# Attention and FFN block with decay: the Wv.Wo projection as three float32r products, the queries' decay moved to GpSimd, states summed from PSUM

### What is the reference?

```python
x = ...                                     # (B, T, E) = (8, 512, 128), N_blk = 4 blocks of T_BLK = 128
xn = layernorm(x)
# attention with decay (DECAY = 0.99)
v = xn @ Wv * (1.0 - DECAY)
k = sigmoid(xn @ Wk + bk)
q = sigmoid(xn @ Wq + bq)
a = einsum('bntd,bnsd->bnts', q, k) * decays          # decays[i, j] = tril(DECAY ** (i - j))
y = einsum('bnts,bnsv->bntv', a, v)
kv_blk = einsum('bntd,bntv->bndv', k, v * decays[T_BLK - 1, :, None])
kv2 = concatenate([zeros_like(kv_blk[:, :1]), kv_blk[:, :-1]], axis=1)
kv = einsum('nm,bmdv->bndv', block_decays, kv2)       # tril(DECAY * (DECAY ** T_BLK) ** (bi - bj))
y2 = einsum('bntd,bndv->bntv', q, kv) * decays[:, :1]
attention = (y + y2).reshape(B, T, Dv) @ Wo
# gated FFN, int32 weights times 1/127, HIDDEN = 384
h = silu(xn @ wg.T) * (xn @ wu.T)
out = x + attention + h @ wd.T
```

### Which lines change?

- `wvo` is rounded to `wvo_hi` on ACT, and `wvo_lo` is what is left, made on VectorE; z is copied from PSUM as `z_hi` by ACT and its rest `z_lo` is made by VectorE. The projection is three float32r matmuls in the place of one float32 matmul.
- The decay with the place in the block is taken off z and put on the queries: the sigmoid writes `q_sig`, and POOL multiplies it into `qT`, for the first sequence behind its work on the FFN weights.
- ACT copies only the first key-value product; VectorE sums the following states with the products read from PSUM. The factor of a block goes into the constant `k_fall`.
- ACT rounds the third FFN chunk (`round_h(b, 2)`) ahead of the queries' sigmoid and not behind it.

Semaphores are declared to match (left out).

```diff
...
+        wvo_hi = sb("wvo_hi", [P, P], F32R)
+        wvo_lo = sb("wvo_lo", [P, P], F32R)
...
+        q_sig = sb2("q_sig", [P, T])
...
-        kv = sb("kv", [P, LB, P])
-        state = sb("state", [P, LB - 1, P])
-        z = sb("z", [P, T])
+        state = sb("state", [P, LB, P])
+        z_hi = sb("z_hi", [P, T], F32R)
+        z_lo = sb("z_lo", [P, T], F32R)
...
                 nc.gpsimd.tensor_tensor(h_lo[:, c], h[:, c], h_hi[:, c].bitcast(F32),
                                         ALU.subtract).then_inc(h_lo_ready[c], 1)

+            def decayed_q(b):
+                pool.wait_ge(q_sig_ready, b + 1)
+                pool.wait_ge(decay_loaded, 16)
+                nc.gpsimd.tensor_tensor(qT[b % 2][:].rearrange("p (n t) -> p n t", n=NB),
+                                        q_sig[b % 2][:].rearrange("p (n t) -> p n t", n=NB),
+                                        rise, ALU.mult).then_inc(q_ready, 1)
+
             def low_ffn(m):
                 pool.wait_ge(ffn_hi_ready, m + 1)
                 pool.wait_ge(ffn_f_ready, m + 1)
...
             rsqrt_var(0)
             for m in range(3):
                 low_ffn(m)
+            decayed_q(0)
             for b in range(B):
                 if b + 1 < B:
                     rsqrt_var(b + 1)
...
                 if b < B - 1:
                     low_h(b, 1)
                     low_h(b, 2)
+                    decayed_q(b + 1)

         @block.scalar
         def _(act):
...

             def sigmoid_q(b):
                 act.wait_ge(q_psum_ready, b + 1)
-                nc.scalar.activation(qT[b % 2][:], ps_q[:], ACT.Sigmoid, bias=bq_c).then_inc(q_ready, 1)
+                nc.scalar.activation(q_sig[b % 2][:], ps_q[:], ACT.Sigmoid, bias=bq_c).then_inc(q_sig_ready, 1)

             def sigmoid_k(b):
                 act.wait_ge(k_psum_ready, b + 1)
...
                 nc.scalar.activation(k_tok[:].rearrange("p n e -> p (n e)"), ps_t[:, 0:LB * P], ACT.Copy,
                                      scale=k_fall).then_inc(k_tok_ready, 1)

-            def copy_kv(b):
+            def first_state(b):
                 act.wait_ge(kv_psum_ready, b + 1)
-                nc.scalar.mul(kv[:].rearrange("p n e -> p (n e)"), ps_a[:, 0:LB * P], BLOCK_DECAY).then_inc(kv_ready, 1)
+                nc.scalar.copy(state[:, 0], ps_a[:, 0:P]).then_inc(first_state_ready, 1)
+
+            def high_z(b):
+                act.wait_ge(z_psum_ready, b + 1)
+                nc.scalar.copy(z_hi[:], ps_z[:]).then_inc(z_hi_ready, 1)

             def high_ffn(m):
                 act.wait_ge(ffn_loaded[m], 16)
...
             float_ffn(2)
             act.wait_ge(vo_psum_ready, 1)
             nc.scalar.mul(wvo[:], ps_o[:, 0:P], 1.0 - DECAY).then_inc(wvo_ready, 1)
+            act.wait_ge(wvo_ready, 1)
+            nc.scalar.copy(wvo_hi[:], wvo[:]).then_inc(wvo_hi_ready, 1)
             sigmoid_q(0)
             sigmoid_k(0)
             act.wait_ge(decay_loaded, 16)
...
                 if b + 1 < B:
                     copy_xT(b + 1)
                 round_h(b, 1)
-                copy_kv(b)
+                first_state(b)
+                round_h(b, 2)
                 if b + 1 < B:
                     sigmoid_q(b + 1)
-                round_h(b, 2)
-                if b + 1 < B:
                     sigmoid_k(b + 1)
+                high_z(b)

         @block.vector
         def _(dve):
...
                 nc.vector.tensor_tensor(att[:], ps_a[:].rearrange("p (n t) -> p n t", n=NB), mask,
                                         ALU.mult).then_inc(att_ready, 1)

-            def sum_state(b):
-                dve.wait_ge(kv_ready, b + 1)
-                nc.vector.scalar_tensor_tensor(state[:, 0], kv[:, 0], BLOCK_DECAY, kv[:, 1],
-                                               ALU.mult, ALU.add).then_inc(state_ready, 1)
-                dve.wait_ge(state_ready, b * (LB - 1) + 1)
-                nc.vector.scalar_tensor_tensor(state[:, 1], state[:, 0], BLOCK_DECAY, kv[:, 2],
-                                               ALU.mult, ALU.add).then_inc(state_ready, 1)
-
-            def scale_z(b):
-                dve.wait_ge(z_psum_ready, b + 1)
-                nc.vector.tensor_tensor(z[:].rearrange("p (n t) -> p n t", n=NB),
-                                        ps_z[:].rearrange("p (n t) -> p n t", n=NB), rise, ALU.mult).then_inc(z_ready, 1)
+            def next_states(b):
+                dve.wait_ge(first_state_ready, b + 1)
+                for n in range(1, LB):
+                    if n > 1:
+                        dve.wait_ge(state_ready, b * (LB - 1) + n - 1)
+                    nc.vector.scalar_tensor_tensor(state[:, n], state[:, n - 1], BLOCK_DECAY, ps_a[:, n * P:(n + 1) * P],
+                                                   ALU.mult, ALU.add).then_inc(state_ready, 1)
+
+            def low_z(b):
+                dve.wait_ge(z_hi_ready, b + 1)
+                nc.vector.tensor_tensor(z_lo[:], ps_z[:], z_hi[:].bitcast(F32), ALU.subtract).then_inc(z_lo_ready, 1)

             def low_h(b, c):
                 dve.wait_ge(h_hi_ready, b * NH + c + 1)
...
             subtract_xT(0)
             norm_stats(1)
             norm_aggregate(1)
+            dve.wait_ge(wvo_hi_ready, 1)
+            nc.vector.tensor_tensor(wvo_lo[:], wvo[:], wvo_hi[:].bitcast(F32), ALU.subtract).then_inc(wvo_lo_ready, 1)
             dve.wait_ge(decay_loaded, 16)
             for b in range(B):
                 silu(b, 0)
...
                 else:
                     low_h(b, 1)
                 gated(b, 2)
-                sum_state(b)
+                next_states(b)
                 if b + 2 < B:
                     norm_stats(b + 2)
                     norm_aggregate(b + 2)
                 if b == B - 1:
                     low_h(b, 2)
-                scale_z(b)
+                low_z(b)
             for i, cols in enumerate(HALVES):
                 residual(B - 1, out_bank[i], cols, B + i)

...
                         weight_product(bank, 2, c, h_hi[:, c, cols], h_lo[:, c, cols], cols, start=start, stop=False)

                 def project(b, parts):
-                    pe.wait_ge(z_ready, b + 1)
+                    pe.wait_ge(z_hi_ready, b + 1)
                     for bank, cols in parts:
-                        nc.tensor.matmul(bank[:, cols], wvo[:], z[:, cols], start=False, stop=True).then_inc(out_psum_ready, 1)
+                        nc.tensor.matmul(bank[:, cols], wvo_lo[:], z_hi[:, cols], start=False, stop=False)
+                        nc.tensor.matmul(bank[:, cols], wvo_hi[:], z_hi[:, cols], start=False, stop=False)
+                        pe.wait_ge(z_lo_ready, b + 1)
+                        nc.tensor.matmul(bank[:, cols], wvo_hi[:], z_lo[:, cols], start=False, stop=True).then_inc(out_psum_ready, 1)

                 query_keys_by_low(0)
                 pe.wait_ge(ffn_hi_ready, 3)
                 if with_lo:
                     pe.wait_ge(ffn_lo_ready, 3)
-                pe.wait_ge(wvo_ready, 1)
+                pe.wait_ge(wvo_hi_ready, 1)
+                pe.wait_ge(wvo_lo_ready, 1)
                 for b in range(B):
                     p, last = b % 2, b == B - 1
                     if b > 0:
...
                         keys(b + 1)
                     for n in range(LB):
                         if n == 0:
-                            pe.wait_ge(kv_ready, b + 1)
+                            pe.wait_ge(first_state_ready, b + 1)
                         else:
                             pe.wait_ge(state_ready, b * (LB - 1) + n)
-                        mm = nc.tensor.matmul(ps_z[:, part(n + 1)], kv[:, 0] if n == 0 else state[:, n - 1],
-                                              qT[p][:, part(n + 1)], start=False, stop=(n == LB - 1))
+                        mm = nc.tensor.matmul(ps_z[:, part(n + 1)], state[:, n], qT[p][:, part(n + 1)], start=False, stop=(n == LB - 1))
                     mm.then_inc(z_psum_ready, 1)
                     down(b, 1, out_parts(b))
                 for part_of_out in out_parts(B - 1):
...
     place = np.arange(P, dtype=np.float64)
     seen = place[:, None] <= place[None, :]
     fall = DECAY ** -place[:, None]
-    decay = np.concatenate([seen * fall, np.broadcast_to(DECAY ** place, (P, P)), fall], axis=1).astype(np.float32)
+    decay = np.concatenate([seen * fall, np.broadcast_to(DECAY ** place, (P, P)), BLOCK_DECAY * fall], axis=1).astype(np.float32)
     arrays = {"x_tok": x_tok, "x_feat": x_feat, "qk_w": qk_w, "vo_w": vo_w, "ffn_w": ffn_w, "decay": decay}
     arrays = {k: np.ascontiguousarray(a) for k, a in arrays.items()}

```

More of the change, by code:

```diff
@@ L116, in build @@
         wvo_ready = sem("wvo_ready")
+        wvo_hi_ready = sem("wvo_hi_ready")
+        wvo_lo_ready = sem("wvo_lo_ready")
         qk_hi_ready = sem("qk_hi_ready")
@@ L136, in build @@
         k_psum_ready = sem("k_psum_ready")
+        q_sig_ready = sem("q_sig_ready")
         q_ready = sem("q_ready")
@@ L143, in build @@
```

(5 more changed lines are left out.)

### What does the profiler show before the change?

The page is one execution under the profiler, slowest core; times in us unless marked ns, Lnnn a source line. Parts: engine busy times, 40 slices in busy tenths (PEclk is TensorE's granted clock), DMA queues, the critical chain, the costliest instruction groups (busy, mean ns, idle before and its releaser), DMA issues.

```text
span 98.5 us, 1581 instructions
## 1 busy us (share of the span) xinstructions
PE 92.2 (94%) x540; PEld 75.6 (77%) x540; DVE 74.3 (75%) x173; ACT 54.0 (55%) x98; POOL 54.8 (56%) x85
## 2 busy tenths in 40 slices
PE   3978989999999999999999999999999999999960
PEld 3967579876998589858987798769985898688840
DVE  0686669968898769966996889687996695679940
ACT  3454777472757287636745374727672775357200
POOL 3071897569654965396558855696539663405000
PEclk9999999999999999999999999999999999999999
DMA  2964330000710054003600090006000410020003
GB/s 62 316 235 169 133 124 0 7 0 0 254 69 0 0 161 169 0 0 114 209 0 0 9 306 11 0 0 213 0 0 0 137 76 7 0 87 22 0 7 107
DMA packets 4617, 7.39 MB, mean 75 GB/s; under 512 B 512, under 2 KB 1792, under 8 KB 4608
## 3 DMA queue, kind: packets, MB, share of 16 engines
q1 hardware_dynamic: 4032, 6.75, 20.7%
q10 hardware_dynamic: 576, 0.53, 1.8%
HBM read 5.18 MB, written 2.10 MB: 74 GB/s over the span
## 4 chain that ended last, share of the span: by engine, by line
PE 82%; DVE 5%; DMA 4%; ACT 3%; issue 2%; SPq 1%
PE ps_a L524 7%; PE ps_o L502 7%; PE ps_z L536 6%; PE ps_o L481 6%; PE ps_o L484 5%; PE ps_a L533 5%; PE ps_z L551 5%; DMA ffn_int<-in_ffn_w 4%; PE ps_t L452 4%; PE ps_g L484 3%; PE ps_g L481 3%; PE ps_u L484 3%; PE ps_u L481 3%; PE ps_t L521 3%; PE ps_q L481 2%
## 5 line engine op out<-in xcount | busy, mean ns | idle before, releaser
L228 POOL TENSOR_TENSOR h_lo<-h,h_hi 128x512 fp32r<-128x512 f32 x22 | 28.5, 1294 | 27.4 <-ACT h_hi L273 27.4
L357 DVE SCALAR_TENSOR_TENSOR silu_g<-ps_g,sig_g 128x512 f32<-128x512 f32 x16 | 11.0, 686 | 7.8 <-ACT sig_g L269 7.8
L273 ACT CAST h_hi<-h 128x512 fp32r<-128x512 f32 x24 | 14.7, 613 | 1.2 <-DVE h L363 1.2
L223 POOL TENSOR_SCALAR xn<-xt,minus_mean,rstd 128x128 f32<-128x128 f32 x28 | 12.1, 448 | 1.2 <-issue 1.0
L269 ACT ACTIVATE sig_g<-ps_g 128x512 f32<-128x512 f32 x16 | 9.6, 598 | 5.8 <-PE ps_g L484 5.8
L269 ACT ACTIVATE sig_g<-ps_q 128x512 f32<-128x512 f32 x8 | 4.8, 598 | 13.2 <-PE ps_q L484 13.2
L481 PE MATMUL ps_o<-h_lo,ffn_hi 128*128 128x512 f32 (+1 forms) x24 | 11.4, 473 | 0.0
L363 DVE SCALAR_TENSOR_TENSOR h<-ps_u,silu_g 128x512 f32<-128x512 f32 x16 | 11.0, 686 | 0.3
L261 ACT ACTIVATE qT<-ps_q,qk_f 128x512 f32<-128x512 f32 x8 | 5.5, 688 | 9.3 <-PE ps_q L471 8.7
L334 DVE BATCH_NORM_STATS2 stats<-xt 128x6 f32<-128x128 f32 x32 | 6.9, 277 | 3.2 <-DMA xt<-in_x_tok 3.2
L484 PE MATMUL ps_o<-h_hi,ffn_hi 128*128 128x512 f32 (+1 forms) x24 | 9.2, 382 | 0.0
(11 more groups left out here) (98 smaller groups left out, 212.6 us busy)
## 6 DMA issues: line engine op xcount, KB each, us to landing
xf<-in_x_feat SPq DMA_DIRECT2D x8, 256.0 KB, 2.9
xt<-in_x_tok SPq DMA_DIRECT2D x7, 256.0 KB, 2.7
out_y<-y_out SPq DMA_DIRECT2D x7, 256.0 KB, 2.1
ffn_int<-in_ffn_w SPq DMA_DIRECT2D x3, 192.0 KB, 4.1
out_y<-y_out SPq DMA_DIRECT2D x2, 128.0 KB, 2.2
qk_f<-in_qk_w ACTq DMA_DIRECT2D x1, 129.0 KB, 3.3
decay_c<-in_decay ACTq DMA_DIRECT2D x1, 128.5 KB, 4.5
xt<-in_x_tok ACTq DMA_DIRECT2D x1, 128.0 KB, 2.7
```

The costliest lines, as they stand in the source:

```text
L223: nc.gpsimd.tensor_scalar(xn[p][:, n], xt[b][:, n], minus_mean[p][:, n:n + 1], rstd[p][:, n:n + 1], ALU.add, ALU.mult).then_inc(xn_ready[b ...
L228: nc.gpsimd.tensor_tensor(h_lo[:, c], h[:, c], h_hi[:, c].bitcast(F32), ALU.subtract).then_inc(h_lo_ready[c], 1)
L273: nc.scalar.copy(h_hi[:, c], h[:, c]).then_inc(h_hi_ready, 1)
L357: nc.vector.scalar_tensor_tensor(silu_g[:, c], gate_bank[c][:], SCALE, sig_g[:, c], ALU.mult, ALU.mult).then_inc(silu_ready, 1)
```

### How long did it take before?

| | before |
|---|---|
| median of 3 runs | 100.41 us (100.16 to 100.6) |
| the profiled execution | 100.29 us, span 98.5 us |
| busy: PE, weight loads (PEld) | 92.2 us (94%), 75.6 us (77%) |
| busy: DVE, ACT, POOL | 74.3 us (75%), 54.0 us (55%), 54.8 us (56%) |
| granted TensorE clock | 1.0 over the whole span |
| chain that ended last | PE 82%, DVE 5%, DMA 4%, ACT 3%, issue 2% |

### What happened to the run time?

Faster: a run takes 0.94% less time than it did.

The kernel after takes 99.23 us (median of 14 runs, 98.74 to 99.82), the kernel before 100.25 us in the same comparison; the ratio is 0.9906, with an interval of 0.9885 to 0.9928. That is 0.9 to 1.0 us faster. The forecast was 99.2 us.

What follows compares the result with a forecast made beforehand. TensorE was taken to set the time. The middle's 2.3 us saving (0.33 us in each of seven sequences), less 1.0 us at the start and 0.1 at the end, gave -1.2 us: 99.2 us, range 98.3 to 100.3.

Steps and rivals of the forecast that it cites:

- The projection's pace: Projection on TensorE, middle sequences: the float32 pair takes 0.87 us, three float32r products 0.69, saving 0.17 us a sequence.
- The rounding of the third chunk: Middle sequences: rounding (0.61 us) fits ACT's 1.25 us idle before the queries' sigmoid; earlier h_lo gains TensorE 0.17 us.
- POOL's load in the middle: Middle sequences: POOL decays queries behind h_lo in about 1.3 us, done near 42.7, a microsecond ahead of their reader.
- The forecast's strongest rival: Middle sequences: POOL delivers queries or normalised tokens 0.4 us late each time, giving 101.3 us; chance of slower 0.07.
- The start: Kernel start: first decayed queries at about 13.5 behind POOL's ffn_lo cost 0.9 us; with 0.1 possible from the mean chain, 1.0.
- the low part of Wv.Wo: Kernel start: it holds the first gate product back by 0.4 us, hidden under the wait for the first decayed queries.
- The 0.1 us for late normalised tokens: Kernel start: the second sequence's mean chain moves behind the queries' decay on POOL and may add 0.1 us.
- The end: Kernel end: one hop more, rounding and then subtracting z, counted as 0.1 us more.

### Why was the prediction right, and which steps in it were not?

The forecast was 99.2 us (98.3 to 100.3), and 99.23 us was measured, 1.0 us less than before (ratio 0.9906, 0.9885 to 0.9928). The main cause is TensorE's pace in the middle: a sequence takes 10.20 us and not 10.52, 2.21 us over seven sequences, of which the first queries and the small subtraction for Wv.Wo take back 0.87 us at the start. Two parts of the change make most of what is left. With only the third chunk rounded earlier and the states summed from PSUM, the kernel took 99.43 us (0.987 to 0.993 of the kernel before), a sequence 10.35 us, and start and end stayed as they were: 1.16 us less by the stages (start, middle and end, each the distance between the same rows of two traces). The three-product projection and the queries' decay on POOL take another 1.06 us off the middle, cost 0.87 us at the start and 0.04 at the end, and so add 0.15 us by the stages.

**The projection's pace, right.** Forecast: a float32 product of 512 columns costs 0.87 us, three float32r products 0.69, so 0.17 us a sequence. Measured: the stretch of the projection and one more product went from 1.10 to 0.94 us, and with the float32 product alone put back into the kernel after, a sequence took 10.35 us and not 10.20. This holds for the pace only: whether it shortens the whole time is open (below). A float32 product costs as much as 3.7 float32r products here (0.87 over 0.233). The Trainium skill, "FP8 and Floating Point Precision", TensorE Precision Notes, says that true FP32 takes four passes through the array; the measured ratio is near to that, and three products in its place took less of TensorE's time.

**The rounding of the third chunk, right in its size and incomplete in its reason.** Forecast: ACT has 1.25 us of idle time for it, h_lo comes before it is wanted, and 0.17 us a sequence is gained. The gain came: 0.63 us went to 0.47. But the step looked only at ACT, POOL and TensorE, and took the order as free by itself. With the order alone moved in the kernel before, the time was 103.24 us, 2.7 us slower: the second sum of the states, begun 0.02 us after POOL's h_lo, took 1.41 us instead of 0.29, and TensorE waited for it in each sequence. With the states summed from PSUM as well, the same order gave 99.43 us and 10.35 us a sequence, both sums at 0.30 us beside a busy POOL. So it is the pair, states from PSUM and the early rounding, that makes the gain. The prediction gave the states' change no part; that the change held both was luck for this term. The Trainium skill, "SBUF — State Buffer", Who interferes with whom, says that a DVE instruction with two SBUF inputs contends with a GpSimd instruction that reads SBUF, and that one with at most one SBUF input outside the 2-port modes does not; the traces agree: 0.29 us alone against 0.80 and 1.41 us beside POOL, and 0.30 us beside POOL with one input in PSUM.

**POOL's load in the middle, right.** Forecast: the decayed queries are done a microsecond ahead of their reader. They were done 1.3 us ahead, and TensorE waited for none of them behind the first sequence. The margin hangs on the order: with the rounding put back behind the sigmoid in the kernel after, both h_lo and the queries came late, a sequence took 10.45 us, and the kernel 100.92 us. The forecast's strongest rival was that POOL delivers 0.4 us late each time. It thus needs another order, and even then it costs 0.25 us a sequence. Its price was also added up wrongly: seven times 0.4 us on top of 99.2 is 102.0 us, and not the 101.3 that was given.

**The start, right in its sum (1.0 forecast, 0.87 measured), wrong in one term.** The first decayed queries were forecast at 13.5 and came at 13.65, behind POOL's work on the FFN weights. But the low part of Wv.Wo was to hold the first gate product by 0.4 us; it held it by about 1.2 (12.66 against 11.28, in a trace that runs 0.2 us later). The 128x128 subtraction, with two inputs in SBUF, took 0.92 us beside POOL. The forecast gave no duration for it. It cost little only because the second wait ended at the same place: the gate products filled the time until the queries came. With the queries decayed on VectorE and the wait for Wv.Wo moved behind, the start was 0.55 us shorter and the kernel took 98.95 us. The 0.1 us for late normalised tokens was not seen.

**The end, right to 0.1 us.** It was forecast at 0.1 us more and measured at 0.03 (8.26 against 8.23). With the float32 product alone put back into the kernel after, the end took 7.93 us, 0.33 less; TensorE then does not wait for the low part of z, for which it stood 0.22 us in the kernel after. That kernel's end is also 0.30 us shorter than the one before, where z was decayed on VectorE behind h_lo and TensorE waited for it. So a gain that the forecast left out nearly cancels a hop that it had put too low.

**What stays open.** The stages from the first queries to the last output sum to 1.31 us less than before, and the timed difference is 0.83 and 0.94 us in the means of two comparisons. Likewise the float32 projection should cost 0.69 us over the kernel after by the stages, and it was 0.21 us in the means of one comparison (99.64 against 99.43), with an estimated uncertainty of 0.26 us from the spread of the times. The spans of the same 24 executions differ by the same 0.21 us (97.83 against 97.62), so what makes up the rest lies within the span. The stages repeat to 0.03 us from profile to profile of one kernel; what lies outside them does not: in the ten profiles the first queries' low product comes between 10.43 and 11.30 us, and the stretch behind the last output lasts 2.29 to 3.29 us. Whether that is chance or something in the kernel after was not separated.

### What carries over to other kernels?

Before moving an operation earlier on one engine, ask what it releases and whom that will hold: here an earlier POOL tile made a 0.29 us VectorE sum last 1.41 us, and only reading one input of the sum from PSUM made the move pay. Where TensorE is the bound, three float32r products in place of one float32 product shortened its work by 0.16 us per 512 columns, if their high and low parts are made in idle time of other engines; at the end of the kernel, where each such hop is waited for, they lost 0.33 us. Weigh such a part by itself against the start that it needs: here two small parts of the change, without the projection, took the kernel to 99.43 us, and all of it to 99.23 and 99.46 in two comparisons. A fixed start cost of 0.9 us took over a third of what seven sequences gained. Two waits that end together can hide each other, as the one for Wv.Wo and the one for the queries did here, so move both before judging either; here they were only moved together.

### What did the runs show of the hardware?

- A VectorE operation with both inputs in SBUF that met one of these POOL operations is shown as one long busy operation and not as a wait: 128x128 took 0.29 us with POOL idle, 0.80 and 1.41 beside h_lo, and the subtraction for Wv.Wo 0.92 beside ffn_lo. Each of the held ones ended 0.14 to 0.15 us behind the POOL operation. The mean of the first sum over the kernel before (0.74 us) therefore says little of its work.
- With one input in PSUM the sum took 0.30 us beside the same h_lo, and the statistics of the tokens, with one input in SBUF, 0.86 us with POOL busy or idle.
- It was seen the other way too, in one place: with the first queries' decay on VectorE, a 128x4 operation of POOL that met it took 0.63 us instead of 0.20.
